# A Perceiver-like layer on one core: earlier loop entry, moved test sums, and a self-attention output projection in three rounded products

**Profiler page.** One profiled execution on the slowest core, in us unless ns is written; L12 is line 12 of the kernel. 1 busy time (PEld: TensorE's weight loads), 2 busy tenths in 40 slices (PEclk: granted clock), 3 DMA queues, 4 the chain that ended last, 5 costly groups with the idle time before them and its releaser, 6 DMA issues. The chain is left out here.

```text
span 1237.6 us, 17224 instructions
## 1 busy us (share of the span) xinstructions
PE 1140.2 (92%) x5989; PEld 716.1 (58%) x5989; DVE 977.4 (79%) x693; ACT 822.8 (66%) x931; POOL 214.3 (17%) x176
## 2 busy tenths in 40 slices
PE   5699999999999999999999999975987659999997
PEld 4365555555555555555555555422764358888885
DVE  4488988898889889889888988985322468888887
ACT  4177777777777777777777777755253126777775
POOL 2000101101101101001011010003500103544454
PEclk9889999999999999999999999997997859999999
DMA  7844353443533443443534434217640269999992
GB/s 228 201 109 105 92 128 83 114 120 75 127 98 97 109 112 88 107 104 91 127 82 113 119 76 101 71 55 218 129 102 1 95 247 356 355 364 353 354 354 74
DMA packets 73016, 183.56 MB, mean 148 GB/s; under 512 B 13867, under 2 KB 14891, under 8 KB 64190
## 3 DMA queue, kind: packets, MB, share of 16 engines
q1 hardware_dynamic: 69232, 172.77, 47.3%
q0 software_dynamic: 3744, 10.28, 3.1%
HBM read 101.05 MB, written 5.41 MB: 86 GB/s over the span
## 5 line engine op out<-in xcount | busy, mean ns | idle before, releaser
L520 DVE TENSOR_TENSOR den_acc<-den_acc,probs 128x2048 f32<-128x2048 f32 x192 | 456.1, 2375 | 97.0 <-ACT probs L399 90.3
L399 ACT ACTIVATE probs<-psum 128x1024 f32<-128x1024 f32 x384 | 382.7, 1027 | 191.1 <-PE psum L301 179.5
L301 PE MATMUL psum<-wide,k_stack 128*128 128x512 f32 x1024 | 338.6, 414 | 18.0 <-DMA wide<-qh 11.2
L301 PEld LDWEIGHTS psum<-wide,k_stack 128*128 128x128 f32 x1024 | 173.4, 189 | 177.6 <-issue 105.6
L338 PE MATMUL psum<-probs,v 128*32 128x512 f32 x1536 | 191.1, 600 | 0.0
L170 POOL TENSOR_TENSOR ctx_l<-ctx_raw,ctx_h 128x512 fp32r<-128x512 f32 x48 | 80.7, 1686 | 630.8 <-ACT ctx_h L403 630.8
L1615 DVE TENSOR_TENSOR wsplit_l<-w,wsplit_h 128x2048 fp32r<-128x2048 f32 x68 | 154.1, 2284 | 5.8 <-ACT wsplit_h L1611 4.7
L520 DVE TENSOR_TENSOR den_acc<-den_acc,x 128x2048 f32<-128x2048 f32 x64 | 153.0, 2390 | 0.1
L1611 ACT CAST wsplit_h<-w 128x2048 fp32r<-128x2048 f32 x68 | 129.7, 1910 | 15.8 <-PE psum L1947 15.8
L399 ACT ACTIVATE x<-psum 128x1024 f32<-128x1024 f32 x128 | 126.5, 1025 | 0.4 <-PE psum L301 0.4
L284 PE MATMUL psum<-wv_h,ctx_h 128*128 128x512 f32 x192 | 76.5, 399 | 12.0 <-DVE wv_l L480 12.0
(11 more groups left out here) (230 smaller groups left out, 1450.3 us busy)
## 6 DMA issues: line engine op xcount, KB each, us to landing
w<-in_w SPq DMA_DIRECT2D x68, 1024.0 KB, 7.1
k_stack<-k_split SPq DMA_DIRECT2D x512, 128.0 KB, 2.7
ctx_raw<-in_ctxT SPq DMA_DIRECT2D x16, 768.0 KB, 4.7
wide<-qh SPq DMA_DIRECT2D x8, 256.0 KB, 6.9
q_stack_s<-qh_s SPq DMA_DIRECT2D x8, 256.0 KB, 3.9
x_in<-in_x SPq DMA_DIRECT2D x1, 1024.0 KB, 10.4
wq<-in_Wq SPq DMA_DIRECT2D x1, 1024.0 KB, 10.9
wide<-ql SPq DMA_DIRECT2D x4, 256.0 KB, 5.6
```

The source lines that it names most:

```text
L301: last = pe.matmul(sbank(j), ks[:, g, j, c * P:c * P + P], qs[:, j, g, :], start=True, stop=True)
L399: act.activation(pr[i % RING][:, 2 * pair:2 * pair + 2, :], ps[:, pair * 1024:pair * 1024 + 1024], ACT.Exp).then_inc((ea_done, eb_done)[pa ...
L520: dve.tensor_tensor(dacc[:, g, :, :], dacc[:, g, :, :], pr[i % RING][:, :, :], ALU.add).then_inc(den_added, 1)
```

**Starting point.**

- Time before: 1235.77 us, median of 3 (1233.71 to 1238.73)
- Profiled execution: 1239.43 us, span 1237.6 us
- TensorE (PE) busy: 1140.2 us, 92%
- VectorE (DVE) busy: 977.4 us, 79%
- ScalarE (ACT) busy: 822.8 us, 66%
- Mean granted clock: 0.959
- Query stacking transfers, SyncE's queue: qh x8 6.9 us, ql x4 5.6 us median to landing
- Spacing of 128x512 passes, TensorE at clock 1.00: fp32 0.43 us (two to a product), fp32r 0.23 us (one)
- One head's scores at clock 1.00: 1.1 us
- 32 products with ones, or with values, at clock 1.00: 2.2 us

**Computes.**

```python
x = x + cross_attention(layernorm(x), ctx)      # x 512x512, ctx 8192x384, 16 heads of 32
x = x + self_attention(layernorm(x))            # causal, ALiBi bias, 16 heads of 32
x = x + moe_ffn(layernorm(x))                   # 8 experts, top 2, hidden 2048

def _L0_attn_ref(x, Wq, Wk, Wv, Wo):
    ...
    attn = jax.nn.softmax(scores, axis=-1)
    out = jnp.einsum('bhqk,bhkd->bhqd', attn, v)
    out = out.transpose(0, 2, 1, 3).reshape(B, T, D)
    return out @ Wo.T
```

**Patch.** The query halves now lie in two pairs of tiles (the second pair in the place of `o_acc`), the first pair of groups is stacked first and TensorE enters the loop on it; block 0 copies into `o_acc` in place of adding to a cleared one. In the tests the sum of the output comes from the division itself, and the other sums move between other work. In self-attention, TensorE starts the projections on the first halves of x, denominators are copied out of PSUM by ScalarE (with their sum), the products with ones and with values are placed apart, tables for Exp and Sqrt are loaded earlier, and the output projection uses rounded halves of the output and of Wo.

```diff
-            qh, ql = [at(n, [P, G, T], pr_at + i * size, F32R) for i, n in enumerate(("qh", "ql"))]
+            oacc_at = s.oacc_at
+            qh, ql = [[at(f"{n}{i}", [P, 2, T], place + j * size // 2, F32R) for i, place in enumerate((pr_at, oacc_at))]
+                      for j, n in enumerate(("qh", "ql"))]
...
-                    stack_q(sp, 0, (0, 1), q_stacked)
-                    stack_q(sp, 2, (0,), q_stacked)
+                    stack_q(sp, 0, (0, 1), q_stacked_first)
+                    sp.wait_ge(q_split, G)
                     sp.dma_start(d["qT_d"].rearrange("(g p) n -> p g n", p=P), qf[:, :, :]).then_inc(wq_in_q_out, 16)
...
-                    stack_q(pool, 2, (1,), q_stacked_pool)
+                    stack_q(pool, 2, (0, 1), q_stacked_pool)
...
-                    pe.wait_ge(q_stacked, 16 * 3 * HG)
-                    pe.wait_ge(q_stacked_pool, 16 * HG)
+                    pe.wait_ge(q_stacked_first, 16 * 2 * HG)
                     scores(0, 0, 0, False)
...
+                                if first and nb == 0 and ni == 2 * CB:
+                                    pe.wait_ge(q_stacked_pool, 2 * 16 * HG)
...
+                        if isinstance(b, int) and b == 0:
+                            dve.tensor_copy(oacc[:, g, :], bank(ps, 4 + g % 2)).then_inc(o_kept, 1)
+                            return
...
-                    dve.memset(oacc[:, :, :], 0.0).then_inc(den_added, 1)
...
-def sums(act, s, layer, g, junk, den, rden, o, junk_free):
+def sums(act, s, layer, g, junk, den, rden, junk_free):
...
-    for i, (src, scale) in enumerate(((den, 1.0), (rden, 1.0), (o, 0.0))):
...
+    for i, src in enumerate((den, rden)):
...
+def divide(dve, s, layer, g, out, o, rden):
+
+    at = (layer * G + g) * 3 + 2
+    return dve.tensor_tensor_reduce(out=out, in0=o, in1=rden, scale=1.0, scalar=0.0, op0=ALU.mult, op1=ALU.add,
+                                    accum_out=s.sums[:, at:at + 1])
...
-                    dve.tensor_tensor(on[:, g, :], oacc[:, g, :], rden[:, g, :], ALU.mult).then_inc(div_done, 1)
+                    divide(dve, s, 0, g, on[:, g, :], oacc[:, g, :], rden[:, g, :]).then_inc(div_done, 1)
...
                     act.activation(on[:, g, :], on[:, g, :], ACT.Identity, bias=s.bv[:, g:g + 1])\
                        .then_inc(o_ready, 1)
+                    sums(act, s, 0, g, junk, bank(ps, g), rden[:, g, :], junk_free)
                 act.wait_ge(bias_in, 32)
                 for i in range(2):
                     act.copy(bh[i][:, :], braw[i][:, :]).then_inc(bias_high, 1)
-                for g in range(G):
-                    sums(act, s, 0, g, junk, bank(ps, g), rden[:, g, :], oacc[:, g, :], junk_free)
...
                 stack_q(sp, 2)
-                stack_k(sp, 2)
...
                 stack_k(pool, 0)
+                stack_k(pool, 2)
+                pool.wait_ge(wh_done, 4)
+                pool.tensor_tensor(wol[:, :, :], w[3][:, :, :], woh[:, :, :].bitcast(F32), ALU.subtract)\
+                    .then_inc(wl_done, 1)
...
                 s.ln.tensor_turn(pe, 1, xn)
-                pe.wait_ge(xl_kept, NC)
...
+                            if g == 0 and b == 1:
+                                pe.wait_ge(xl_kept, NC)
                             for k in range(NC):
+                                if g == 0 and i == 0 and n < NC:
+                                    pe.wait_ge(xh_kept, k + 1)
+                                    if k == 0:
+                                        pe.wait_ge(xl_kept, 1)
...
-                def weighted(g):
+                def denominators(g):
 
                     pe.wait_ge(e_done, g * HG + HG)
                     if g:
+                        pe.wait_ge(den_kept, g)
+                    over_keys(g, 7, lambda c, h: s.ones[:, 0:D]).then_inc(den_made, 1)
+
+                def weighted(g):
+
+                    if g:
                         pe.wait_ge(o_kept, g)
-                        pe.wait_ge(junk_free, 3 * g - 2)
-                    over_keys(g, 7, lambda c, h: s.ones[:, 0:D]).then_inc(den_made, 1)
                     over_keys(g, 6, lambda c, h: v[:, c, h * D:h * D + D]).then_inc(o_made, 1)
...
                     if h and h % HG == 0:
+                        denominators(h // HG - 1)
+                    if h > HG and h % HG == 2:
                         weighted(h // HG - 1)
+                denominators(G - 1)
                 weighted(G - 1)
 
+                pe.wait_ge(wl_done, 4)
                 for g in range(G):
-                    pe.wait_ge(o_kept, g + 1)
+                    pe.wait_ge(ol_kept, g + 1)
                     for t in range(NT):
-                        last = pe.matmul(bank(ps, t), oT[:, g, t * P:t * P + P], w[3][:, g, :],
-                                         start=(g == 0), stop=(g == G - 1))
+                        for m, (o, wo) in enumerate(((oTh, woh), (oTh, wol), (oTl, woh))):
+                            last = pe.matmul(bank(ps, t), o[:, g, t * P:t * P + P], wo[:, g, :],
+                                             start=(g == 0 and m == 0), stop=(g == G - 1 and m == 2))
...
-                    dve.wait_ge(den_made, g + 1)
+                    dve.wait_ge(den_kept, g + 1)
                     if g >= 2:
-                        dve.wait_ge(junk_free, 3 * (g - 2) + 2)
-                    dve.reciprocal(rden[g % 2][:, :], bank(ps, 7)).then_inc(r_done, 1)
+                        dve.wait_ge(junk_free, g - 1)
+                    dve.reciprocal(rden[g % 2][:, :], den[g % 2][:, :]).then_inc(r_done, 1)
                     dve.wait_ge(r_done, g + 1)
                     dve.wait_ge(o_made, g + 1)
-                    dve.tensor_tensor(oT[:, g, :], bank(ps, 6), rden[g % 2][:, :], ALU.mult).then_inc(o_kept, 1)
+                    divide(dve, s, 1, g, oT[:, g, :], bank(ps, 6), rden[g % 2][:, :]).then_inc(o_kept, 1)
+                    dve.wait_ge(oh_kept, g + 1)
+                    dve.tensor_tensor(oTl[:, g, :], oT[:, g, :], oTh[:, g, :].bitcast(F32), ALU.subtract)\
+                       .then_inc(ol_kept, 1)
...
+                s.ln.scalar_roots(act, 1)
                 act.copy(wh[0][:, :, :], w[0][:, :, :]).then_inc(wh_done, 1)
-                s.ln.scalar_roots(act, 1)
                 act.copy(wh[1][:, :, :], w[1][:, :, :]).then_inc(wh_done, 1)
...
                 act.copy(wh[2][:, :, :], w[2][:, :, :]).then_inc(wh_done, 1)
+                act.activation(junk[:, 0:1], s.eps[:, :], ACT.Exp)
...
-                def test(g):
+                def keep_den(g):
+
+                    act.wait_ge(den_made, g + 1)
+                    if g >= 2:
+                        act.wait_ge(r_done, g - 1)
+                    at = (G + g) * 3
+                    act.activation(den[g % 2][:, :], bank(ps, 7), ACT.Copy,
+                                   accum_out=s.sums[:, at:at + 1]).then_inc(den_kept, 1)
+
+                def keep_oh(g):
+
+                    act.wait_ge(o_kept, g + 1)
+                    act.copy(oTh[:, g, :], oT[:, g, :]).then_inc(oh_kept, 1)
+
+                def sum_reciprocal(g):
 
                     act.wait_ge(r_done, g + 1)
-                    act.wait_ge(o_kept, g + 1)
-                    sums(act, s, 1, g, junk, bank(ps, 7), rden[g % 2][:, :], oT[:, g, :], junk_free)
+                    if g:
+                        act.wait_ge(junk_free, g)
+                    at = (G + g) * 3 + 1
+                    act.activation(junk[:, :], rden[g % 2][:, :], ACT.Copy,
+                                   accum_out=s.sums[:, at:at + 1]).then_inc(junk_free, 1)
...
+                    if h == HG - 1:
+                        act.copy(woh[:, :, :], w[3][:, :, :]).then_inc(wh_done, 1)
                     if h % HG == 2 and h > HG:
-                        test(h // HG - 1)
-                test(G - 1)
+                        keep_den(h // HG - 1)
+                    if h % HG == 1 and h > 2 * HG:
+                        keep_oh(h // HG - 2)
+                        sum_reciprocal(h // HG - 2)
+                keep_den(G - 1)
+                keep_oh(G - 2)
+                sum_reciprocal(G - 2)
+                act.activation(s.ln.std[:, 0:1], s.eps[:, :], ACT.Sqrt)
+                keep_oh(G - 1)
+                sum_reciprocal(G - 1)
```

More of the change, by code:

```diff
@@ L145, in cross_attention @@
             names = ("x_in", "ctx0_in", "wv_in", "wk_in", "wq_in_q_out", "small_in", "consts", "w_high", "w_low",
-                     "q_done", "q_copied", "q_split", "den_cleared", "q_stacked", "q_stacked_pool")
+                     "q_done", "q_copied", "q_split", "den_cleared", "q_stacked_pool", "q_stacked_first")
             (x_in, ctx0_in, wv_in, wk_in, wq_in_q_out, small_in, consts, w_high, w_low,
-             q_done, q_copied, q_split, den_cleared, q_stacked, q_stacked_pool) = \
+             q_done, q_copied, q_split, den_cleared, q_stacked_pool, q_stacked_first) = \
                 [sem(ctx, n) for n in names]
@@ L177, in stack_q @@
```

(50 more changed lines are left out.)

**Estimate beforehand.** The prediction left the long key/value loop untouched and cut TensorE's waits at the seams before and behind it: 8.5 + 3.5 + 3 + 13 + 2.5 + 1.3 = 32 us, giving 1204 us, 1193 to 1216 in 8 of 10 cases.

**Outcome.** The kernel now needs 2.2% less time.

The new kernel takes 1208.64 us (median of 4 runs, 1208.15 to 1209.77), the kernel before, with a fourth run, 1236.74 us: a ratio of 0.978 (95% interval 0.975 to 0.980), 28.1 us less. The profiled executions differ by 29.9 us (spans 1237.6 and 1207.7).

| Stretch | before, us | after, us | gained | forecast |
|---|---|---|---|---|
| start to first scores of the key/value loop | 59.53 | 49.41 | 10.1 | |
| first scores to first reciprocal behind the loop | 769.84 | 777.63 | -7.8 | both: 8.5 |
| from there to self-attention's first statistics | 29.40 | 24.24 | 5.2 | 3.5 |
| to the first exponential (projections) | 47.71 | 46.19 | 1.5 | 3 |
| to the output projection (attention) | 55.02 | 40.17 | 14.9 | 13 |

The account below looks back on a forecast made before the run.

Parts of the forecast that it names:

- Main cause: self-attention: Self-attention groups: denominators copied out first and sums out of the chain, 10 to 11 us a group for about 15; about 13 us.
- the copy of the denominators: Self-attention: denominators copied out first, named together with moving the sums out of the chain; about 13 us over the stage.
- Loop entry: Before the key/value loop: TensorE waits for eight query stacking transfers, not sixteen; first scores near 50.5 us, 8.5 us gained.
- the second half is wanted only eight units later: Key/value loop entry: the query's second eight stacking transfers are needed only eight units later; part of the 8.5 us term.
- Cross test: Behind the loop: ScalarE's twelve sums hide between divisions; bias write-back ends the block near 854.5, not 858.3 us; 3.5 us.
- Projections: Self-attention's projections: TensorE no longer waits for all low halves of x, and the Exp table is loaded ahead; 3 us.
- The early Exp table: Projections: the Exp table (1.28 us) is loaded ahead; part of the 3 us term.
- Output projection: Self-attention's output projection: 48 rounded passes (11.0 us) replace 32 fp32 passes (14.0 us), preparation mostly hidden; 2.5 us.
- Early Sqrt table: The Sqrt table is loaded early; 1.3 us gained.
- The way to the other side: Second-half transfers fight the first, multiply-and-sum slow, half clock stays through attention and output: about 1243 us; slower given 0.01.
- the fear that it would be slow: VectorE's fused multiply-and-sum is slow; one part of the case for about 1243 us, no size of its own.

**Why the prediction was right, and where its terms were off.**

The forecast was 1204 us (1193 to 1216), 32 us of gain; the kernel takes 1208.64 us, 28.1 us less than before. The direction and the main cause were right; several terms of the sum were not, and that the total came this near is in part luck: 4.1 us of the 29.9 us between the two profiles lie in code that was not changed.

**Main cause: self-attention (forecast 13 us, measured 14.9).** The kernel is faster mainly because ScalarE's exponentials no longer stand behind the division of a finished group. It was said that ScalarE's test sums, which waited for the divided output of a group, held up the exponentials, and these TensorE. That is shown. From the first exponential to the output projection the stage took 55.0 us before and 40.2 us after. With only ScalarE's order put back, so that it again waits for each group's division before it goes on with exponentials, the stage takes 57.0 us and the kernel 1226.75 us: 16.8 us more in the stage, 18.1 us more in the kernel, of the 28.1 us gained. Of the 14.9 us, 9.5 are TensorE's idle time (12.1 us, now 2.6) and 5.4 are busy time at another clock (mean granted 0.81, now 0.96; the products with ones of one group ran 4.38 us, now 2.36). The forecast took 10 to 11 us a group; it is 9.6.

The forecast named the copy of the denominators beside the sums' new place. With ScalarE's order and TensorE's put back, but that copy kept, the stage takes 54.6 us: by itself the copy, with all the rest of the change, moved it by less than half a microsecond. The split of the products with ones from those with values, which the forecast did not price, brings nothing: with them together again the stage takes 39.6 us and the kernel 1208.75 us.

**Loop entry (forecast 8.5 us, measured 2.3).** The first scores did start when only eight stacking transfers had landed, at 49.4 us in place of 59.5, a microsecond earlier than said. (The forecast's own start, 50.5 us, is 9.0 us before 59.5; its sum took 8.5.) The step that failed was "the second half is wanted only eight units later", taken as if nothing else were wanted before. ScalarE's fourth unit writes over the query's own tile and waits for the query's copy to DRAM. Before, that copy was issued at 53.3 us and landed in 8.3 us, at 61.6, long before the fourth unit of a loop that began at 59.5. After, it is issued at 44.3 us among GpSimd's eight stacking transfers and the keys', lands after 21.3 us, at 65.6, and ScalarE stands 9.2 us. Without that copy (which only the rare general path reads) the loop takes 768.8 us from its first scores in place of 777.6, and the kernel 1204.04 us. The condition was in the code, and its row in the trace; the forecast had priced the new first wait and not the next one. The Trainium skill says in "DMA: Bandwidth & Descriptors", section "Issuing engines are not separate DMA queues", that transfers started by different engines run on the same DMA engines and interleave. The traces agree: GpSimd's eight transfers landed in 10.2 and 11.7 us median beside the copy, and in 8.7 and 9.7 us in the kernel without it.

**Cross test (forecast 3.5 us, measured 5.2).** The mechanism was right, and only the size was off. The block's end was put near 854.5 us, 3.3 us behind the start of the last write-back's issue at 851.2 us; now self-attention's first statistics come 2.4 us behind it (848.9 to 851.3 us). The forecast's own difference, 858.3 less 854.5, is 3.8 and not 3.5. With eight sums back at the end the block takes 26.4 us, against 24.2 without and 29.4 with twelve.

**Projections (forecast 3 us, measured 1.5).** The early Exp table is there: before, the first exponential came 2.10 us after the first scores, and now 1.24. TensorE's start moved by 0.8 us, and not by the 1.7 us that 3 us leave beside the table's 1.28. The square root was put ahead of the rounding of Wq, but its table load comes only when the moments are ready. Before, the table load ran while the moments were still being made, so the root was there 3.2 us after the first statistics; now it is 4.1 us.

**Output projection (forecast 2.5 us, measured 2.3 to its first add).** Forty-eight passes 0.23 us apart against 32 that are 0.43 us apart, the preparation hidden. With full fp32 put back that stretch takes 11.5 us again and the kernel 1212.97 us. So the rounded projection is a small part of the gain. From the first add to the feed-forward it takes 0.3 us longer (7.75 in place of 7.50), with one more small operation on sums and limits there.

**Early Sqrt table (forecast 1.3 us, measured none).** It is loaded at 937.5 us by the new line, and again at 957.2 us behind the branch to the general path, where it was loaded before too. From the feed-forward block's start to the gate product it is 9.5 us against 9.4. The Trainium skill says in "ScalarE activation tables: per-element evaluation and per-set limits", section "Table sets in the compiler and the runtime", that the back end places table loads per block; the second load, 1.28 us long, agrees.

**What the forecast did not have: 4.1 us behind self-attention**, in code that was not touched. It goes with TensorE's clock in the routing: 3.2 us lie behind the gate's result, and 0.9 us in the gate product (7.0 us at granted clock 0.50 before, 6.1 us at 0.75 after). Profiles of other kernels with the same feed-forward have it or not (last section). Without it the profiles would differ by 25.8 us, so it made up for most of the 6.2 us that the loop entry fell short, and that is luck.

**The way to the other side (about 1243 us).** The first eight stacking transfers did not land later for those of the second half (5.3 and 5.6 us median, 6.9 and 5.6 before), the fused multiply-and-sum was not slow (0.69 us), and the mean granted clock of the attention stage is 0.96.

**What to carry to other kernels.**

Where an engine both feeds the critical chain and does side work, look at what its side work waits for: ScalarE was busy 25.3 us of the attention stage before and 27.1 us after, so its work grew; what cost 15 us was its position behind a division. When a wait is relaxed, list the next waits on the same path with their new landing times before adding up a gain; a transfer that is issued earlier into a busy set of DMA engines may land later. Before counting on a table that is loaded early, look whether a branch or block start lies between it and its use, as for Sqrt here, or whether the load had been hidden behind a wait already, as for the root ahead of the projections.

**What was not expected of the hardware.**

- A 1 MB copy to DRAM took 8.3 us from issue to landing when issued at 53.3 us, and 21.3 us when issued at 44.3 us with eight 256 KB transfers from GpSimd's queue (10.2 and 11.7 us median to landing) and 128 KB key transfers around it. It was issued 9 us earlier and landed 4 us later.
- The feed-forward, with the same instructions, has two lengths. From the gate's result to the end it took 240.2 to 240.7 us in five profiles (the kernel before among them) and 237.3 to 237.5 us in three (the new kernel, fp32 projection, late cross sums). The difference starts in 32 small products of the routing: in the five they ran nearly all at granted clock 0.50 and took 6.5 to 6.8 us, in the three the clock was back at 1.00 (2.4 GHz) 2.8 to 3 us into them and they took 5.2 to 5.3 us; the first products of the experts then took 0.40 us each from the start, and 0.63 us for some 3 us in the five. (0.50 and 1.00 are its two levels, 1.2 and 2.4 GHz.) The two timelines, before:

```profile
1011.30 6.71 PE L1703 MATMUL psum<-chosen,xn 128*128 128x128 f32 x32 [6.37 <-DVE chosen L1824]
...
1021.44 0.63 PE L1947 MATMUL psum<-wsplit_h,xg_l 128*128 128x512 f32 x1
```

and after:

```profile
984.62 5.26 PE L1772 MATMUL psum<-chosen,xn 128*128 128x128 f32 x32 [6.36 <-DVE chosen L1893]
...
993.02 0.39 PE L2016 MATMUL psum<-wsplit_h,xg_l 128*128 128x512 f32 x1
```

TensorE had idled 6.4 us ahead of these products in both. The gate product has two lengths of its own, 6.1 and 7.0 us, and they do not go together with these: the kernel with the late cross sums had 7.0 us and then the short feed-forward, the one with ScalarE's order put back 6.1 us and then the long one. What decides between the two was not tested; 3 us of a single profile can come or go with it, so a small change ahead of such a stretch is judged by its own stage and not by the span.
- The multiply with a running sum costs VectorE as much as the plain multiply, 0.69 us for 128x512 in seven of eight (one of the cross test took 1.58 us, where the plain multiply took 1.59 us), and 0.08 us more to read the sum; the fear that it would be slow was not borne out.
